# Layer 2 of a four-layer graph network: TensorE sums more of the shares within a block of eight nodes

### What is the reference?

```python
d = jnp.sum(adj, axis=-1)
norm_adjT = jnp.swapaxes(adj, 1, 2) * dinv[:, :, None]

def step(h, i):
    x = jnp.take(h_e, i, axis=1)
    row = jnp.take(norm_adjT, i, axis=1)
    x_par = jnp.einsum('bj,bjd->bd', row, h)
    iou = x @ W_ioux.T + b_ioux + x_par @ W_iouh.T + b_iouh
    r, z = jnp.split(iou, 2, axis=1)
    r, z = (jax.nn.sigmoid(r), jax.nn.sigmoid(z))
    hc = jnp.tanh(x @ W_coux.T + b_coux + x_par * r @ W_couh.T + b_couh)
    h_new = z * x_par + (1.0 - z) * hc
    h = jax.lax.dynamic_update_slice(h, h_new[:, None, :], (0, i, 0))
    return (h, None)
h_out, _ = jax.lax.scan(step, h_e, jnp.arange(n))
```

### Which lines change?

For every block but the first, TensorE also sums the shares of four nodes (the last three of the block before, and the block's own node 0) in rows 4 to 7 of the block. They are turned in the gap behind node 1's candidate product, copied by ScalarE behind node 1's tanh, and multiplied (`own_rows`) ahead of node 2's candidate product. VectorE's multiplication and addition have four rows fewer behind nodes 5, 6, 7 and 0. The sums of the bank are added in four pieces instead of three: rows 0 and 1 at node 7 and rows 2 and 3 at node 0, then row 4 at node 3 and rows 5 to 7 at node 4. The weights' runs in `bdiag` start four columns earlier, and they are loaded in the block before instead of in the same block. At node 5 all eight states are still turned, as before. The diff is cut to its core:

```diff
+OWN = 4
...
-        RUN = [(SB - e) * BLK for e in range(SB)]
+        RUN = [OWN + (SB - e) * BLK for e in range(SB)]
...
-        wide = sb("wide", [P, 2 * BLK + 1, T])
-        p2, p2_far = wide[:, 0:BLK + 1, :], wide[:, BLK + 1:2 * BLK + 1, :]
+        wide = sb("wide", [P, 11, T])
+        p2, p2_far = wide[:, 0:6, :], wide[:, 6:11, :]
...
-        cnt_of = [BLK - 1 - k + (BLK if k >= BLK - LAG else 0) for k in range(BLK)]
+        cnt_of = [BLK - 1 - k + (BLK - OWN if k >= BLK - LAG else 0) for k in range(BLK)]
...
+        def coef_rows(n):
+
+            return min(BLK - 1 - OWN if n % BLK == 0 and n > 0 else cnt_of[n % BLK], N - 1 - n)
+
         def wide_rows(n):
 
-            return max(0, min(cnt_of[n % BLK], N - 1 - n) - 1)
+            return max(0, coef_rows(n) - 1)
...
+        def copies(e):
+
+            return 2 * min(e, NBLK - 1) + 1 + (1 if e == NBLK else 0)
...
             for m in range(NBLK):
-                if 0 < m < NBLK - 1:
-                    load_near(m)
+                if m == 0:
+                    load_near(1, range(GB))
...
+                    if k == 3 and 0 < m < NBLK - 1:
+
+                        if (m + 1) % SB == 0:
+                            sp.wait_ge(s_c2p, m * BLK + 3)
+                        else:
+                            need(sp, s_acc, (m + 1) // SB * SB)
+                    if m > 0 and m < NBLK - 1 and k in (3, 4):
+                        load_near(m + 1, range(6 * (k - 3), 6 * (k - 2)))
...
+                    if k == BLK - 2 and 0 < m < NBLK - 1:
+                        load_near(m + 1, range(12, GB))
...
+            def copy_first_states(e):
+
+                need(act, s_hscr, 16 * (e - SB + 1))
+                need(act, s_acc, SB * (e // SB))
+                act.wait_ge(s_tp, 2 * e)
+                a.activation(h8[0:SB * GB, e % SB, :, :], bank_tr[0:SB * GB, :].rearrange("p (g d) -> p g d", d=P),
+                             ACT.Copy).then_inc(s_ta, 1)
...
+                if k == 1 and m > 0:
+                    copy_first_states(m)
                 if k == BLK - LAG:
                     copy_states(m)
...
             def add_wide(n):
                 dve.wait_ge(s_p2, mults(n))
-                if n % BLK in (0, 1, BLK - 1):
-                    need(dve, s_acc_read, added[0])
+                need(dve, s_acc_read, added[0])
...
+                if first_row == OWN:
+                    dve.wait_ge(s_own, m)
...
                 if n > 0 and wide_rows(n - 1):
                     add_wide(n - 1)
+                if m > 0 and k == OWN:
+                    add_near(m, OWN + 1, BLK - 1)
...
                 if k == BLK - 1 and n < N - 1:
                     add_near(m + 1, 0, 1)
+                if m > 0 and k == OWN - 1:
+                    add_near(m, OWN, OWN)
...
                 if m > 0 and k == 0:
-                    add_near(m, 2, 4)
-                if m > 0 and k == 1:
-                    add_near(m, 5, 7)
+                    add_near(m, 2, OWN - 1)
...
-            def turn_group(e):
+            def turn_group(e, part=None):
 
                 n0, n1 = group_nodes(e)
+                if part:
+                    n1 = n0 + part
...
+            def own_rows(e):
+
+                pe.wait_ge(s_ta, 2 * e)
+                pe.wait_ge(s_near[e % 2], 16 * GB * (e // 2 + 1))
+                pe.wait_ge(s_acc_read, 4 * (e - 1) + 2)
+                for gg in range(NG):
+                    ins = add(acc_banks[e % 2][:, :].rearrange("p (i b g) -> p g b i", g=NG, i=BLK)[:, gg, :, OWN:BLK],
+                              h8[0:SB * GB, e % SB, gg, :], bd_near[e % SB][0:SB * GB, gg, :, 0:OWN])
+                ins.then_inc(s_own, 1)
...
                 filled = near_early(m, k, 0) + far(m, k, 0)
+                if k == 2 and m > 0:
+                    own_rows(m)
+                    filled += 2
...
                 filled = near_early(m, k, 1) + far(m, k, 1)
+                if k == 1 and m > 0:
+                    turn_group(m, SB)
+                    filled += 2
...
-                if k != BLK - LAG:
+                if k != BLK - LAG and not (k == 1 and m > 0):
```

More of the change, by code:

```diff
@@ L139, in graph_layers @@
         far_cols = NG * NG * NG * SB * BLK
-        bdiag = sb("bdiag", [P, (SB + 1) * SB // 2 * T * BLK + 3 * far_cols])
-        RUN = [(SB - e) * BLK for e in range(SB)]
+        bdiag = sb("bdiag", [P, ((SB + 1) * SB // 2 * BLK + SB * OWN) * T + 3 * far_cols])
+        RUN = [OWN + (SB - e) * BLK for e in range(SB)]
         bd_near, o = [], 0
@@ L148, in graph_layers @@
         CLEARED = near_cols
-        first = sb("first", [P, 52 * T])
+        first = sb("first", [P, 40 * T])
         adj_s = first[:, 0:UN * N].rearrange("p (u n) -> p u n", u=UN)
@@ L281, in graph_layers @@
         s_far = [sem("far_adj"), sem("far_adj_last")]
-        s_tp, s_ta = sem("states_turned"), sem("states_copied")
+        s_tp, s_ta, s_own = sem("states_turned"), sem("states_copied"), sem("own_rows_summed")
         s_acc, s_acc_read = sem("near_sum"), sem("near_sum_added")
@@ L357, in graph_layers @@
         o_st = [sem(f"o_st{i}") for i in range(HALF)]
-        s_diag_in, s_diag_eps, s_diag_out = sem("diagonal_loaded"), sem("diagonal_plus_eps"), sem("diagonal_stored")
+        s_diag_in, s_diag_out = sem("diagonal_loaded"), sem("diagonal_stored")
         q_x2, q_ht = sem("x2_ready"), sem("first_states_turned")
@@ L459, in _, with load_near @@
             pipeline(sp, T, [(6, store_at), (2, load_adj), (2, load_x4), (6, store_adjn), (4, load_biases), (5, load_weights2), (8, load_band)])
-            def load_near(e):
-                if e % SB == 0 and e > 0:
-                    sp.wait_ge(s_acc, e)
+            def load_near(e, part):
                 n0, n1 = group_nodes(e)
-                run = (near_last(e) - e) * BLK
-                for b in range(GB):
-                    src = bass.AP(an_scr.tensor, b * NG * N * N + n0 * N + (e + 1) * BLK,
+                run = OWN + (near_last(e) - e) * BLK
+                for b in part:
+                    src = bass.AP(an_scr.tensor, b * NG * N * N + n0 * N + (e + 1) * BLK - OWN,
                                   [[N, n1 - n0], [N * N, NG], [1, run]])
@@ L474, in load_coef_row, with store_states @@
                 n = m * BLK + k
-                rows_ = min(cnt_of[k], N - 1 - n)
+                rows_ = coef_rows(n)
                 src = bass.AP(c_scr.tensor, n * BAND * T, [[0, P], [1, rows_ * T]])
                 sp.dma_start(first[:, cf_first[k] * T:(cf_first[k] + rows_) * T], src).then_inc(s_cf[k], 16)
-            def store_states(e, count):
+            def store_states(e):
                 n0, n1 = group_nodes(e)
-                sp.wait_ge(s_ta, count)
+                sp.wait_ge(s_ta, copies(e))
                 sp.dma_start(h_scr[n0:n1, :, :].rearrange("k (b g) d -> (k b) (g d)", g=NG),
@@ L495, in load_states @@
                     sp.dma_start(h32(s)[p0 + q0:p0 + q1, :, :].rearrange("p g d -> p (g d)"), src).then_inc(s_h32, 16)
+            sp.wait_ge(cleared, 2)
+            for u in range(UN):
+                sp.wait_ge(s_anout[u], 16 * (T // UN))
+            load_near(0, range(GB - 4))
             sp.wait_ge(s_cts, 1)
@@ L503, in _ @@
                 load_coef_row(0, k)
-            sp.wait_ge(cleared, 2)
-            load_near(0)
+            load_near(0, range(GB - 4, GB))
             for u in range(UN):
@@ L517, in _ @@
                             load_coef_row(m + 1, k)
+                    if k == 3 and 0 < m < NBLK - 1:
[5 more added lines that the diff above has]
+                        load_near(m + 1, range(6 * (k - 3), 6 * (k - 2)))
                     if k == BLK - LAG:
-                        store_states(m, m + 1)
+                        store_states(m)
                     if k == BLK - 2 and m < NBLK - SB and m % SB == SB - 1:
                         load_states(m)
+                    if k == BLK - 2 and 0 < m < NBLK - 1:
+                        load_near(m + 1, range(12, GB))
                     if k == 1 and 0 < m <= NBLK - SB and m % SB != 0:
@@ L552, in _ @@
                 sp.dma_start(two(ac_in, p), at_scr[2 * p:2 * p + 2, :, :].rearrange("t n m -> n t m")).then_inc(ac_ld[p], 16)
-            store_states(NBLK, NBLK + 1)
+            store_states(NBLK)
             sp.wait_ge(s_hscr, 16 * (NBLK + 1))
@@ L640, in _ @@
             pool.wait_ge(s_diag_in, 16)
-            g.tensor_scalar(diag[:, :], diag[:, :], eps1[0:T, 0:1], 1.0, ALU.add, ALU.add).then_inc(s_diag_eps, 1)
-            pool.wait_ge(s_diag_eps, 1)
+            g.tensor_scalar(diag[:, :], diag[:, :], eps1[0:T, 0:1], 1.0, ALU.add, ALU.add).then_inc(s_const, 1)
+            pool.wait_ge(s_const, 8)
             for u in range(UN):
@@ L789, in copy_states @@
                 need(act, s_acc, SB * (e // SB) if e < NBLK else 0)
-                act.wait_ge(s_tp, e + 1)
+                need(act, s_own, min(e, NBLK - 1))
+                act.wait_ge(s_tp, copies(e))
```

(16 more changed lines are left out.)

### What did one profiled run look like?

One profiled execution on the slowest core, in us unless ns is written; L12 is line 12 of the kernel. 1 busy time (PEld: TensorE's weight loads), 2 busy tenths in 40 slices (PEclk: granted clock), 3 DMA queues, 4 the chain that ended last, 5 costly groups with the idle time before them and its releaser, 6 DMA issues. The chain is left out here.

```text
span 738.3 us, 19698 instructions
## 1 busy us (share of the span) xinstructions
PE 686.8 (93%) x4870; PEld 613.3 (83%) x4870; DVE 653.8 (89%) x3043; ACT 466.9 (63%) x1464; POOL 249.6 (34%) x564
## 2 busy tenths in 40 slices
PE   5999999999999988899888899899888999999997
PEld 4999999999988877788777777788777789999984
DVE  6999999999948888888888888888888779999986
ACT  3899999999974444433444434444444478888874
POOL 5566666666536300020001000000000058776752
PEclk9999999999999999987999999999999999999999
DMA  5345444443325664433244334433232132444423
GB/s 157 109 105 131 122 120 104 119 103 103 79 55 133 121 79 123 138 86 87 75 123 113 82 78 123 123 99 87 68 106 66 57 99 73 134 127 123 137 80 94
DMA packets 120280, 76.42 MB, mean 104 GB/s; under 512 B 29129, under 2 KB 111565, under 8 KB 119797
## 3 DMA queue, kind: packets, MB, share of 16 engines
q1 hardware_dynamic: 117640, 73.26, 37.7%
q0 software_dynamic: 1440, 1.38, 1.6%
q10 hardware_dynamic: 1088, 0.52, 0.3%
HBM read 53.78 MB, written 21.33 MB: 102 GB/s over the span
## 5 line engine op out<-in xcount | busy, mean ns | idle before, releaser
L1188 PE MATMUL bank<-xh,w_t 128*128 128x128 f32 (+1 forms) x642 | 133.4, 295 | 5.3 <-ACT xh L766 0.3
L777 ACT ACTIVATE rg<-bank,bias 128x64 f32<-128x64 f32 x128 | 40.3, 315 | 151.9 <-PE bank L1188 151.9
L1188 PEld LDWEIGHTS bank<-xh,w_t 128*128 128x128 f32 x642 | 97.0, 193 | 22.8 <-DVE xh L1057 21.6
L660 POOL TENSOR_TENSOR rs<-mv,epsc 128x2 f32<-128x2 f32 x96 | 22.3, 233 | 202.0 <-DVE mv L1111 201.1
L627 POOL DMA_DIRECT2D bdiag<-an_scr x36 | 22.0, 617 | 172.9 <-DVE xh L1083 160.8
L1188 PE MATMUL bank<-terms,w_t 128*128 128x64 f32 x254 | 55.1, 299 | 25.8 <-DVE terms L1050 24.6
L1188 PEld LDWEIGHTS bank<-terms,w_t 128*128 128x128 f32 x254 | 38.7, 192 | 46.2 <-DVE terms L1050 45.5
L663 POOL TENSOR_TENSOR rs<-rs,mhalf 128x2 f32<-128x2 f32 x96 | 72.5, 755 | 7.5
L1071 DVE TENSOR_TENSOR wide<-first,xh 128x384 f32<-128x384 f32 (+3 forms) x126 | 65.3, 518 | 4.5 <-DVE xh L1057 0.3
L798 ACT ACTIVATE hc<-bank,bias 128x64 f32<-128x64 f32 x128 | 40.2, 314 | 44.9 <-PE bank L1188 42.9
L1276 PE MATMUL bank<-below,ident 128*128 128x128 f32 x392 | 67.2, 285 | 0.2 <-ACT slots L791 0.2
(11 more groups left out here) (152 smaller groups left out, 2185.9 us busy)
## 6 DMA issues: line engine op xcount, KB each, us to landing
first<-c_scr SPq DMA_DIRECT2D x15, 320.0 KB, 3.6
first<-c_scr SPq DMA_DIRECT2D x15, 288.0 KB, 3.5
first<-in_adj_dram SPq DMA_DIRECT2D x64, 64.0 KB, 2.0
at_scr<-slots SPq DMA_DIRECT2D x64, 64.0 KB, 2.0
ae_scr<-slots SPq DMA_DIRECT2D x64, 64.0 KB, 2.0
an_scr<-first SPq DMA_DIRECT2D x64, 64.0 KB, 2.0
bdiag<-ae_scr SPq DMA_DIRECT2D x32, 128.0 KB, 2.2
bdiag<-at_scr SPq DMA_DIRECT2D x32, 128.0 KB, 2.4
```

Source lines behind the costliest of these rows:

```text
L660: g.tensor_tensor(rs[:, :, 0:1], mv[:, :, 1:2], epsc[:, 0:2].rearrange("p (a b) -> p a b", b=1), ALU.add).then_inc(q_ve[i], 1)
L777: a.activation(rg[:, :], bR[:, col:col + T], ACT.Sigmoid, bias=bias[:, 2:3]).then_inc(s_r2, 1)
L1188: return mm(out_, l, r, start=start, stop=True, skip_group_check=True)
```

### How long did it take before?

| what | value |
|---|---|
| median of three executions | 739.64 us (737.86 to 740.67) |
| the profiled execution's own time | 740.03 us |
| its span | 738.3 us, granted TensorE clock 0.99 of full speed |
| PE busy | 686.8 us (93%), 4870 instructions |
| DVE busy | 653.8 us (89%), 3043 instructions |
| ACT busy | 466.9 us (63%), 1464 instructions |
| POOL busy | 249.6 us (34%), 564 instructions |
| layer 2's states (L1057) | first at 222.5 us, last at 587.1 us |

### Faster or slower?

The edit cost 1.8% of the run time.

The changed kernel takes 753.31 us (745.95 to 754.96), the kernel before 738.75 us beside it: a ratio of 1.0179, 95% interval 1.0125 to 1.0234. It is slower, by 1.3 to 2.3%. An execution over 1.5% above the fastest of its kernel counts as slow, and every ratio here is of the others alone, so it isn't the quotient of the medians beside it. The profiled execution took 752.47 us, with a span of 750.7 us; its layer 2 lasts 377.0 us from the first state to the last, against 364.6 us before. The difference in the span, 12.4 us, lies wholly in layer 2.

The account below looks back on a forecast made before the run. Layer 2's recurrence of 128 dependent steps was taken as the bound, its cell chain waiting for VectorE behind nodes 5 and 6. Saving 1.7 us, less 0.26 and 0.6, nets 0.8 per block, 12 over 15 blocks: 728 us, between 718 and 738.

Parts of the forecast that it names:

- The failed step: Layer 2's weight loads: they start a block earlier, so none should be waited for; no cost charged.
- The saving: VectorE behind nodes 5, 6, 7 and 0, and shorter work at nodes 0 and 1: 1.7 us saved per block.
- The price of a multiplication: VectorE's multiplication ahead of the row addition shortens likewise by 0.26 us; saved about 0.25 us at node 5, 0.1 at node 6.
- The price of the sums: Per block, TensorE's eight more operations take 1.8 us, mostly hidden, 0.6 charged; rows 5 to 7's addition adds 0.26 us.
- Node 4's part: VectorE's addition of rows 5 to 7 goes into node 4's step in full, 0.26 us.
- The strongest case on the other side: Turning, copy and four sums chain through nodes 1 and 2, gates queue behind: 1.9 us lost per block, about 747; slower 0.08.

### Why was the prediction wrong?

Forecast were 728 us, between 718 and 738, and faster; measured were 753.3 us against 738.8.

**The failed step: that the weights' transfers start a block earlier, so that none is waited for.** The prediction put this term at nothing; late transfers, and the clock that halved behind the waits for them, are the main cause of the outcome. The weights of a block are needed at its node 2 now, and not at its node 6. Loading them a block earlier put twelve loads, 7.3 us of SyncE's queue, into nodes 3 and 4, ahead of the store of the states. The kernel before, with nothing but the new times of loading, took 748.7 us (ratio 1.0121). The changed kernel, with nothing but the loads at other nodes (block 2's weights from node 0 of block 1 on, the others from node 2 on and in fours, so that the store isn't held up), took 731.2 us (ratio 0.9908). So the order of the transfers alone turns a loss into a gain.

There were two separate late transfers. The far states of blocks 4, 8 and 12, stored states of earlier blocks that are read back, came late, because their loading is issued behind the store in the same queue: 7.2 to 7.8 us behind node 5's state instead of 5.2 to 5.4 us. In the changed kernel's block 3 SyncE's queue issues nothing from 312.4 to 314.9 us, until the store has landed; such waits are 10.2 us in all in layer 2, 2.0 us in the kernel before. By the Trainium skill ("DMA: Bandwidth & Descriptors", Anatomy of one DMA) a transfer's semaphore wait happens on the issuing sequencer before dispatch, not in the DMA engines; the trace agrees. The length of these waits isn't the loss itself: with the transfers repaired they are 7.6 us, and TensorE waits for far states for 0.8 us in all instead of 5.9. The last weights of block 2 came late because GpSimd's scattered store of the diagonal, 19 us long, was under way: with the store held back the step to node 2 of block 2 took 3.56 instead of 9.14 us, and the one execution of that kernel 738.8 us. Before the change the same store took 21 us, and TensorE had no wait there.

**What the prediction did not have at all: the clock behind a wait.** Right behind the 4.2 us for which TensorE waited in block 2 the granted clock fell from 1.00 to 0.50 for 6.6 us, and it fell to half again behind the waits for far states in blocks 4, 8 and 12. Over layer 2 it was 0.94 with the change, 0.98 before and 0.99 with the transfers repaired. The four blocks with waits (2, 4, 8, 12) were 16.1 us longer than with the transfers repaired, waits and slow clock together.

Another 6.4 us lie in blocks 5, 10 and 14, which have no long wait, only a halved clock. That late transfers caused these three falls is not shown. Falls without a long wait are in other profiles too: two in the kernel before (0.55 of full speed for 7.3 us in block 4, 0.53 for 6.5 us in block 5), and one with the transfers repaired (0.51 for 6.6 us in block 4). TensorE had been busy for 4.05 of 4.5 us, 4.05 of 5.0 us and 4.13 of 4.9 us ahead of them, and for 4.0 to 4.2 of about 5 us ahead of the three of the changed kernel. Three of four executions of the changed kernel had clocks of 0.966 to 0.970 at 752 to 755 us and the fourth 0.982 at 746 us; even that one is slower than all four of the kernel before beside it (740.7 us at most).

**The saving: right.** The forecast was 1.7 us per block from shorter multiplications and additions. With the rows shortened alone, layer 2 lost 25.8 us, 1.7 us for each of 15 blocks. The steps that became shorter are those that the forecast named, nodes 6, 7, 0 and 1, by 0.3 to 0.5 us each. The price of a multiplication was taken over from that of an addition; measured, it fell by the same 0.26 us (from 757 to 492 ns behind node 5).

**The price of the sums: right in kind, too small by 0.2 us per block.** The charge was 0.6 us for TensorE's products and 0.26 us for the addition that moved to node 4, 0.86 us per block. With the transfers repaired, layer 2 lasts 354.6 us, and 338.8 us with the shorter rows alone: 15.7 us, or 1.05 us per block. Node 4's part is 0.3 us, as forecast. Node 2's is 0.9 us: the four sums take 1.0 us in the gap ahead of the candidate's product and push it back. In all, four turnings take 0.44 us and four sums 1.03 us of TensorE, less than the 1.8 us that the forecast counted; it took too much of this as hidden (0.6 us was charged). In block 6 of the changed kernel the reset product on VectorE ends at 371.44 us, but the candidate's product starts only at 373.02 us (timelines of VectorE and of TensorE: start us, us):

```profile
371.21 0.23 DVE L1069 TENSOR_TENSOR rx<-rg,xh 128x64 f32<-128x64 f32 x1
```

```profile
371.35 0.39 PE L1225 MATMUL bank<-bdiag,early 116*128 116x128 f32 x2
371.67 1.10 PE L1225 MATMUL bank<-bdiag,slots 64*128 64x64 f32 x8
372.70 0.49 PE L1225 MATMUL bank<-xh,w_t 128*128 128x128 f32 x2
373.02 0.33 PE L1225 MATMUL bank<-rx,w_t 128*128 128x64 f32 x2
```

**The strongest case on the other side named the wrong chain.** It had the turning, the copy and the sums lose 1.9 us in every block, for 747 us. The turning at node 1 costs nothing that shows (that step is 2.56 us, and the shortest of all steps take 2.53), and with three quarters of the new turnings and sums taken out the kernel still took 744.7 us (ratio 1.0050, 1.0008 to 1.0091).

The sum of layer 2: 25.8 us saved, 15.7 us for the sums, and 22.5 us between the changed kernel and the repaired one (377.0 less 354.6 us) give the 12.4 us that were measured. Of the 22.5 us, 16.1 belong to late transfers and the clock behind them, and 6.4 to falls of the clock whose cause is open. The first two alone give 10.0 us saved, where 12 us were forecast. Each of these figures is read from one profile of a kernel.

### What carries over to other kernels?

A change that moves the first use of a loaded buffer forward has to be costed on the issuing queue: count the issue times of everything placed ahead of a store or load with a deadline, and compare with the length of the steps it is placed in. Faster steps bring every deadline nearer as well. Look also for long transfers elsewhere that nobody waited for so far: a consumer that comes earlier can land inside one. A wait of TensorE is worth more than its length, since the clock can be halved for several microseconds behind it.

### What did the runs show of the hardware?

- In the changed kernel the granted clock stayed at half for 6.6 us behind a wait of 4.2 us, in which TensorE had been busy for 0.77 of 5 us; eight passes took 1.94 us there and 1.10 us at the full clock.
- A software-issued store of 32 KB in single elements took 17 to 21 us to land; with the change, the DMA engines were 97% busy in the last 5 us of it. A store of the states that was issued while it was under way took 8.7 us to land with the change and 13.7 us before it, and 3.4 us where the long store was held back. By the Trainium skill ("DMA: Bandwidth & Descriptors", Queues, rings and completion order) an engine goes round robin between its queue rows packet by packet, so another queue's small packets can hold up a load; that holding the store back removed block 2's wait agrees with that, though no run here shows the order of the packets.
- The new products with half of the rows and half of the columns (64x64) are hardly cheaper than full ones: eight such passes take 1.10 us, and a pair starts every 0.26 us, where pairs with 128x128 are followed by the next 0.22 to 0.28 us later. The number of columns alone doesn't set it: pairs with 128x64 (`rx`, `terms`) are followed by the next 0.17 us later.
